# A gated attention and mixture-of-experts block: adding expert results into the output itself, and taking each tile's token column straight from the list of places

**Profile.** The page is one execution under the profiler, slowest core; times in us unless marked ns, Lnnn a source line. Parts: engine busy times, 40 slices in busy tenths (PEclk is TensorE's granted clock), DMA queues, the critical chain, the costliest instruction groups (busy, mean ns, idle before and its releaser), DMA issues.

```text
span 1085.3 us, 27728 instructions
## 1 busy us (share of the span) xinstructions
PE 931.6 (86%) x6044; PEld 779.2 (72%) x6045; DVE 720.2 (66%) x1835; ACT 642.2 (59%) x1541; POOL 595.3 (55%) x569
## 2 busy tenths in 40 slices
PE   4799795979798784149999999999999999999990
PEld 4566573757566542049999999999999999999990
DVE  7777776787767725607666776767676677666650
ACT  4587584757576462116666676666666666666650
POOL 5221334344444446635776676766767667677651
PEclk9799897989798986559999999999999999999996
DMA  3202202020101001527989999999999999999776
GB/s 115 76 1 67 83 6 88 0 86 21 42 21 43 31 14 41 166 66 169 230 183 218 211 219 211 204 218 207 220 218 202 223 201 225 206 203 192 130 128 177
DMA packets 68737, 145.53 MB, mean 134 GB/s; under 512 B 13104, under 2 KB 15664, under 8 KB 68560
## 3 DMA queue, kind: packets, MB, share of 16 engines
q0 software_dynamic: 36928, 79.56, 37.8%
q1 hardware_dynamic: 31760, 65.39, 18.6%
HBM read 96.57 MB, written 52.00 MB: 137 GB/s over the span
## 4 chain that ended last, share of the span: by engine, by line
PE 53%; POOL 2%; issue 1%; DMA 1%; ACT 0%; DVE 0%; POOLq 0%; ACTq 0%
PE s_max L863 9%; PE s_max L867 9%; PE s_max L872 9%; PE s_exp L887 7%; PE s_exp L891 6%; PE t_ps L849 6%; PE s_exp L889 3%; PE o_ps L855 3%; POOL places L527 2%; DMA acc<-q_stage,add_idx 0%; DMA probs<-expert_rows,tile_tokens 0%; PE tq_ps L840 0%; DMA token_of<-places 0%; POOL acc L582 0%; PE tk_ps L835 0%
## 5 line engine op out<-in xcount | busy, mean ns | idle before, releaser
L582 POOL DMA_INDIRECT acc<-q_stage,add_idx x144 | 227.8, 1582 | 136.8 <-DMA acc<-q_stage,add_idx 94.6
L579 POOL DMA_INDIRECT probs<-expert_rows,gather_idx x142 | 165.4, 1165 | 55.0 <-issue 41.5
L1169 DVE TENSOR_REDUCE maxima<-s_max 128x2 f32<-128x512 f32 x240 | 156.4, 687 | 42.6 <-PE s_max L678 31.8
L962 ACT ACTIVATE probs<-s_exp 128x512 f32<-128x512 f32 x256 | 144.1, 608 | 64.2 <-PE s_exp L695 62.8
L527 POOL DMA_INDIRECT places<-token_of_row,place x128 | 125.8, 983 | 49.8 <-issue 37.5
L1037 ACT CAST xT_hi<-t_ps 128x512 fp32r<-128x512 f32 x146 | 85.8, 588 | 110.2 <-PE t_ps L849 107.6
L1452 DVE CAST hT_hi<-o_ps 128x256 fp32r<-128x256 f32 x144 | 60.8, 422 | 119.3 <-PE o_ps L855 119.3
L872 PE MATMUL s_max<-qT,xT_lo 128*128 (+1 forms) x580 | 138.2, 360 | 0.0
L1068 ACT ACTIVATE q_stage<-s_exp,w_tok x144 | 99.2, 689 | 61.8 <-PE s_exp L891 61.6
L695 PE MATMUL s_exp<-qT,kT 128*128 128x512 f32 x256 | 111.8, 486 | 23.2 <-DMA qT<-maxT 15.5
L863 PE MATMUL s_max<-qT,xT_hi 128*128 (+1 forms) x580 | 126.8, 341 | 0.8 <-ACT xT_hi L1037 0.8
(11 more groups left out here) (182 smaller groups left out, 1623.7 us busy)
## 6 DMA issues: line engine op xcount, KB each, us to landing
w_gu<-in_L_ffn_w_gate SPq DMA_DIRECT2D x32, 384.0 KB
w_gu<-in_L_ffn_w_up SPq DMA_DIRECT2D x32, 384.0 KB
w_dn<-in_L_ffn_w_down SPq DMA_DIRECT2D x32, 256.0 KB
w_dn<-in_L_ffn_w_down SPq DMA_DIRECT2D x64, 128.0 KB
expert_rows<-rows_sb SPq DMA_DIRECT2D x8, 544.0 KB, 2.8
x_in<-in_x SPq DMA_DIRECT2D x8, 512.0 KB, 4.9
x_res<-in_x SPq DMA_DIRECT2D x8, 512.0 KB, 4.4
acc<-x SPq DMA_DIRECT2D x8, 512.0 KB, 3.3
```

The costliest lines, as they stand in the source:

```text
L579: pool.indirect_dma_start(xg[slot], None, rows_d, bass.IndirectOffsetOnAxis(tokens.bitcast(U32), 0)).then_inc(x_got[slot], 16)
L582: pool.indirect_dma_start(acc_d, bass.IndirectOffsetOnAxis(tokens.bitcast(U32), 0), y[slot], None, compute_op=ALU.add).then_inc(y_sent[slo ...
L962: act.activation(probs[j % 2][:, c, half * 2 * S:(half + 1) * 2 * S], s_exp[half], ACT.Exp, scale=SCORE_SCALE).then_inc(sexp_free, 1)
L1169: dve.tensor_reduce(maxima[:, c, 4 * j + 2 * i:4 * j + 2 * i + 2], banks[u % len(banks)][:, :].rearrange("p (a s) -> p a s", a=2), AX.X, A ...
```

**Starting point.**

| what | value |
|---|---|
| measured time, median of three | 1084.31 us |
| profiled execution, its own time | 1087.0 us |
| profiled execution, span | 1085.3 us |
| TensorE (PE) busy | 931.6 us, 86% |
| VectorE (DVE) busy | 720.2 us, 66% |
| ScalarE (ACT) busy | 642.2 us, 59% |
| GpSimd (POOL) busy | 595.3 us, 55% |
| mean granted TensorE clock | 0.919 of full speed |

**Task.**

```python
x = x + tanh(g_xattn) * attention(layernorm(x), ctx, ctx)
n = layernorm(x)                                  # 2048 tokens x 512
probs = softmax(n @ router_w.T)                   # 32 experts
rw, sel = top_k(probs, 8); rw = rw / sum(rw)
for e in range(32):                               # widths 512 -> 192 -> 512
    w_e = sum(where(sel == e, rw, 0), axis=-1)
    acc += (silu(n @ w_gate[e]) * (n @ w_up[e])) @ w_down[e] * w_e[:, None]
x = x + tanh(g_ffn) * acc
```

**Modification.** The accumulator in device memory goes: the attention result is stored in the output, and the indirect adds of the expert stage go there too, so that the copy at the end is left out. The compacted table goes as well: ScalarE reads two column numbers per tile from a short list, and takes the columns for the gather and for the add from the list of places as it was read back. Since the output has no spare rows, places that no token fills are turned, for the add, into a token in the same partition that does not use the expert (a padding row's weight is zero); which token that is, is gathered with four small VectorE operations in each round and finished after the last. In the last attention round the batch before it is routed one head group earlier and its places are made in head group 6; GpSimd's scatters are put in another order there. The weights of the first two experts are loaded and split earlier.

```diff
-        acc_d = nc.dram_tensor("acc", [ROWS, D], F32, kind="Internal").ap()
+        out_rows = out.rearrange("b s d -> (b s) d")
...
+        token_of = sb("token_of", [P, COLS + 1])
+        add_to = sb("add_to", [P, COLS + 1], I32)
...
+        ROUTE_AT = {False: {("X", 0): 3, ("X", 1): 4, ("L", 0): 5, ("R", 0): 7},
+                    True: {("X", 0): 2, ("X", 1): 3, ("L", 0): 4, ("R", 0): 6}}
...
+                if r.tail_only:
+                    loaded(1)
+                    sp.sem_inc(w_ready, 1)
...
+                if r.last:
+                    load_expert(0, 0)
+                    load_expert(1, 1)
...
-            load_expert(0, 0)
-            load_expert(1, 1)
+            rounds(sp, body)
             with sp.Fori(1, E // 2) as n:
                 for slot in range(2):
 
                     sp.wait_ge(gu_split, n * 2 + (slot - 1))
                     sp.wait_ge(dn_split, n * 2 + (slot - 1))
                     load_expert(n * 2 + slot, slot)
-
-
-            sp.wait_ge(moe_done, 1)
-            out_rows = out.rearrange("b s d -> (b s) d")
-            for n in range(COPIES):
-                rows = slice(n * T // COPIES, (n + 1) * T // COPIES)
-                sp.dma_start(out_rows[rows, :], acc_d[rows, :]).then_inc(out_done, 16)
-            sp.wait_ge(out_done, COPIES * 16)
...
+                if r.last:
+                    scatter(b - 2, q, range(SC * TOP_K))
+                    add_x(b, q, r.m, 0)
+                    add_x(b, q, r.m, 1)
+                    scatter(b - 1, 1 - q, range(per))
+                    add_x(b, q, r.m, 2)
+                    add_x(b, q, r.m, 3)
+                    scatter(b - 1, 1 - q, range(per, SC * TOP_K))
+                    return
                 for g in range(GROUPS):
...
-            pool.wait_ge(tiles_ready, 1)
-            hold(pool, pool_hold)
-
-            def gather(slot, tokens):
+
+            def gather(slot):
+                tokens = gather_idx[:, slot:slot + 1]
...
-                pool.indirect_dma_start(acc_d, bass.IndirectOffsetOnAxis(tokens.bitcast(U32), 0), y[slot], None,
+                pool.indirect_dma_start(out_rows, bass.IndirectOffsetOnAxis(tokens.bitcast(U32), 0), y[slot], None,
...
+                if i in (0, 3):
+                    pool.wait_ge(idx_ready, 1 if i == 0 else 2)
+                hold(pool, pool_hold)
+                gather(i % 4)
...
-            pool.sem_inc(moe_done, 1)
...
-            for c in range(2):
-                m = pe.matmul(tq_ps[:, c * P:(c + 1) * P], vals_wide[:, c * P:(c + 1) * P], ident[:, :],
-                              start=True, stop=True)
             m.then_inc(lists_ps, 1)
 
-            pe.wait_ge(places_back, 16)
-            for c in range(COL_PARTS):
-                m = pe.transpose(tk_ps[:, c * P:(c + 1) * P], token_of[:, c * P:(c + 1) * P], ident[:, :])
-            m.then_inc(turned_ps, 1)
-            pe.wait_ge(chosen_ready, 1)
-            pe.wait_ge(turned, 1)
-            for c in range(COL_PARTS):
-                m = pe.matmul(tq_ps[:, 0:TILE_COLS], tokens_T[:, c * P:(c + 1) * P],
-                              chosen[:, c * TILE_COLS:(c + 1) * TILE_COLS], start=(c == 0), stop=(c == COL_PARTS - 1))
-            m.then_inc(tiles_ps, 1)
+            pe.wait_ge(unserved_ready, 1)
+            pe.transpose(tq_ps[0:E, 0:P], unserved[:, :], ident[:, :]).then_inc(unserved_ps, 1)
+            pe.wait_ge(unserved_wide, 1)
+            pe.transpose(tk_ps[:, 0:E], unserved_T[:, :], ident[0:E, 0:E]).then_inc(unserved_back, 1)
...
                 if r.tail_only:
+                    split_gu_hi(0)
+                    split_dn_hi(0)
                     evac_rows(r.t("X", 0), 0)
                     evac_rows(r.t("X", 1), 1)
+                    split_gu_hi(1)
                     router_exp(b - 1)
                     return
...
+            def column_of(i):
+                at = slice(i, i + 1) if isinstance(i, int) else bass.ds(i, 1)
+                return act.value_load(lists[0:1, at], min_val=0, max_val=COLS)
+
+
+            def take_weights(i, e, ahead):
                 act.copy(w_tok[:, bass.ds(i & 3, 1)], x_ring[:, bass.ds((i & 3) * XW + (e + D), 1)])
-                act.copy(gather_idx[:, bass.ds(i & 3, 1)], tile_tokens[:, bass.ds(i + 4, 1)]).then_inc(wtok_ready, 1)
+                act.copy(gather_idx[:, bass.ds(i & 3, 1)], token_of[:, bass.ds(ahead, 1)]).then_inc(wtok_ready, 1)
...
-                e = expert_of(i + 2)
+                e, ahead, column = expert_of(i + 2), column_of(i + 6), column_of(i)
                 rows_hi(i + 2)
                 silu(i + 1, other)
-                take_weights(i + 2, e)
+                take_weights(i + 2, e, ahead)
                 act.wait_ge(y_open, i + 1)
-                act.copy(add_idx[:, bass.ds(slot, 1)], tile_tokens[:, bass.ds(i, 1)])
+                act.copy(add_idx[:, bass.ds(slot, 1)], add_to[:, bass.ds(column, 1)])
                 act.wait_ge(y_full, i + 1)
                 act.wait_ge(wtok_ready, i + 1)
...
-            split_gu_hi(0)
-            split_dn_hi(0)
-            split_gu_hi(1)
-            act.wait_ge(turned_ps, 1)
-            act.copy(tokens_T, tk_ps[:, :]).then_inc(turned, 1)
             act.wait_ge(lists_ready, 1)
-            act.wait_ge(tiles_ready, 1)
+            act.wait_ge(idx_ready, 2)
             rows_hi(0)
-            take_weights(0, 0)
+            take_weights(0, 0, column_of(4))
             rows_hi(1)
-            take_weights(1, 0)
+            take_weights(1, 0, column_of(5))
             silu(0, 0)
+            act.wait_ge(adds_ready, 1)
...
+                wait(dve, place_ready, b + 1)
+                for c in range(SC):
+                    step(dve.tensor_scalar(unserved_in[:, c, :], mask[:, c, :], 0.5, token[:, c:c + 1],
+                                           ALU.is_lt, ALU.mult))
+                settle()
+                for c in range(SC):
+                    step(dve.tensor_tensor(unserved[:, :], unserved[:, :], unserved_in[:, c, :], ALU.max))
+                    settle()
...
                 if r.tail_only:
+                    split_gu_lo(0, 0)
+                    split_gu_lo(0, 1)
+                    split_dn_lo(0)
...
-                        if j == 5:
+                        at = ROUTE_AT[r.last]
+                        if j == at["L", 0]:
                             route(b - 1, 1 - q, r.t("L"))
-                        if j == 6:
+                        if j == at["L", 0] + 1:
                             route_top(b - 1, 1 - q)
-                        if j == 7:
+                        if j == at["R", 0]:
                             add_ranks(b - 1, 1 - q, r.t("R"))
+                            if r.last:
+                                place_ranks(b - 1, 1 - q)
                 if not r.last:
                     take_max(b + 1, KV_HEADS - 1)
...
-                if not r.first:
+                if not r.first and not r.last:
                     place_ranks(b - 1, 1 - q)
...
-            dve.wait_ge(place_ready, B)
+            dve.sem_inc(unserved_ready, 1)
...
-                step(dve.tensor_scalar(vals_wide[:, c * P:(c + 1) * P], zeros[:, 0:P], tile_vals[:, c, 0:1], None,
-                                       ALU.add))
...
-            for c in range(COL_PARTS):
-                step(dve.tensor_scalar(chosen[:, c * TILE_COLS:(c + 1) * TILE_COLS], tq_ps[:, 0:TILE_COLS],
-                                       col_no[:, c:c + 1], None, ALU.is_equal))
-            step(dve.tensor_scalar(pad_token[:, :], tq_ps[:, 0:TILE_COLS], float(COLS), spare_no[:, 0:1], ALU.is_ge,
-                                   ALU.mult))
...
-            split_gu_lo(0, 0)
-            split_gu_lo(0, 1)
-            split_dn_lo(0)
             split_gu_lo(1, 0)
-            dve.wait_ge(tiles_ps, 1)
-            dve.tensor_tensor(tile_tokens[:, :], tq_ps[:, 0:TILE_COLS], pad_token[:, :], ALU.add).then_inc(tiles_ready, 1)
-            dve.wait_ge(tiles_ready, 1)
+
+            dve.wait_ge(unserved_ps, 1)
+            step(dve.tensor_reduce(unserved_top[:, :], tq_ps[0:E, 0:P], AX.X, ALU.max))
+            settle()
+            dve.tensor_scalar(unserved_T[:, :], zeros[0:E, 0:P], unserved_top[:, 0:1], None,
+                              ALU.add).then_inc(unserved_wide, 1)
+            dve.wait_ge(unserved_back, 1)
+            step(dve.scalar_tensor_tensor(out=unserved_in[:, 0, :], in0=unserved[:, :], scalar=0.0, in1=tk_ps[:, 0:E],
+                                          op0=ALU.is_equal, op1=ALU.mult))
+            settle()
+            step(dve.tensor_tensor(unserved[:, :], unserved[:, :], unserved_in[:, 0, :], ALU.max))
+            settle()
+            step(dve.tensor_scalar(unserved[:, :], unserved[:, :], -float(S), 0.0, ALU.add, ALU.max))
+            settle()
+            step(dve.tensor_copy(add_to[:, COLS:COLS + 1], unserved[:, E - 1:E]))
+            step(dve.tensor_scalar(unserved_in[:, 1, :], unserved[:, :], spare_no[:, 0:1], None, ALU.subtract))
```

(155 more changed lines are left out.)

4 lines of the change are left out of this document (removed).

**Predicted.** The prediction took the hand-over, set by GpSimd, and the end as stretches hanging on neither attention nor expert matmuls. Its sum was 1084.3 - 12.5 (hand-over) - 16.8 (end copy) + 3 (VectorE operations) = 1058.0 us, range 1051 to 1066.

**Effect.** New time over old: 1.037, so slower.

The changed kernel takes 1125.23 us (median of four runs, 1121.76 to 1127.63), against 1084.34 us for the kernel before in the same series (median of four). The ratio is 1.037, with a 95% interval of 1.0337 to 1.0403: slower by 40.9 us. The profiled execution took 1126.03 us, with a span of 1123.9 us, 38.6 us more than before.

The account below looks back on a forecast made before the run.

Parts of the forecast that it names:

- the two loads: ScalarE, each expert tile: two register loads gained, counted as nothing because ScalarE waits 0.94 us there for the transposes.
- its way to slower: Expert tiles: loads or padding rows added into real rows lengthen about 142 tiles by 0.22 us, 31 us; slower 0.02.
- The rival about the adds: Expert stage: adds into the output or onto padding rows are slower; without loads, stage stays near 624 us, time near 1125.
- The four VectorE operations a round: Between token update and statistics, VectorE without idle: four small operations cost 0.5 us for six rounds, 3 us.
- The hand-over: From routing to the first expert tile, set by GpSimd: first gather at about 463 us, some 12.5 us earlier.
- The part behind the scatters: Scatters' end to first gather: read-back 4.4 us with its wait, and one small copy with hand-overs, 1 us.
- The part of the scatters: GpSimd's last sixteen scatters: 19.9 us from 444.40 before; after, from about 437.5 to near 457.5 us.
- The end: After the last sums land: adding into the output removes the copy from 1068.48 to span end 1085.3, saving 16.8 us.

**Why the prediction was wrong.**

The main cause: two register loads that ScalarE gained in each of 144 expert tiles. The changed kernel took 1125.2 us instead of 1084.3, and its expert stage 623.8 us instead of 581.6, 42.2 us more. With the two loads alone added to the kernel before, their values unused, it took 1127.3 us, 41.2 us over the 1086.1 us of the kernel before in the same series. With them alone left out of the changed kernel (and with them the choice of rows), it took 1080.4 us, the stage 580.4 us.

- **The step that failed.** The prediction set the two loads against 0.94 us that ScalarE's eviction of the transposed rows waited in a tile, and counted nothing. It looked at the idle time of the engine and gave the loads no price on the engine's sequencer, the part that works through its instructions. A load of this kind occupies the sequencer for 0.6 us (280 ns for the load at the median, the rest register arithmetic and a check, and single loads of up to 1.1 us), so two need about 1.2 us, more than the 0.94 us; and one such load was already there. With three, one pass of ScalarE's tile loop took 4.1 us in the chain (503.0 to 507.1 us), and from one eviction to the next it was 4.28 us on the mean, 0.29 us more than the 3.99 us before. The prediction named this as its way to slower, 0.22 us a tile, and gave it a chance of 0.02. The price of a load stood in the trace of before, where the loop has one (285 ns at the median, 971 at the most, for the load's record).
- **It behaves as a threshold.** With one of the two added loads left out (and with it the choice of the rows to gather), the kernel took 1089.3 us against 1086.1 for the kernel before and the stage 589.7 us: the first load costs the stage 8 to 9 us (against the kernel before, and against the changed kernel with neither load), the second 34. This fits a sequencer whose pass stays, with one load more, mostly under the time of TensorE's tile, and with two does not.
- **The rival about the adds fell.** Adding into the output, with the padding sent to real rows, was the other suspect. Without the loads the adds still went to the output, though to rows of a constant table, and the stage was as short as before (580.4 us). The kernel with one load kept the padding's adds, and its stage was 8.1 us longer than before, load included, so nothing near the 42.2 us is left for them. And the kernel before slowed down with the loads while its adds stayed in the accumulator.
- **The four VectorE operations a round were under-priced.** The prediction counted 3 us for all rounds; the rounds became 12.6 us longer. With the operations left out for the first four of the batches, the kernel gained 14.0 us and the last transpose of maxima came 13.0 us earlier; without the loads the same omission gained 9.9 us (1070.6 instead of 1080.4). Per round it is 1.9 to 2.8 us over all traces, not 0.5. They stand between the token update and the statistics of the next normalisation, in a chain where VectorE has no idle: in one round the stretch from the token update to the normalised rows grew from 5.8 to 7.0 us, and TensorE's wait for the first maxima of the next round from 1.89 to 3.18 us. Where the rest of a round's growth arises was not isolated.
- **The hand-over was shortened, by half of what was forecast.** The forecast was 12.5 us from the places of the last batch to the first gather; it was 6.3 us (32.7 instead of 39.0). The part behind the scatters came out as forecast: the table's transposes and multiplication are gone, and from the end of the scatters to the first gather it is 5.5 us instead of 11.2. The part of the scatters was misread. The prediction took it that GpSimd was busy with the batch before until 444.4 us, and that the last sixteen scatters need 19.9 us from their start. In fact the first of the sixteen went out at 439.1 us, 2.6 us after its places were ready, and what followed was a pause of 4.4 us among the sixteen, which took 25.2 us. The changed kernel kept the pause, 5.6 us, and its sixteen took 26.2 us; they start 1.0 us after their places, so 1.6 us were gained there and not 6.9. With the third expert's weights held back the pause was 3.05 us, so the weight transfers make under half of it; what makes the rest was not found.
- **The end.** The copy into the output is gone, as forecast, but the stretch from the last eviction to the end shrank by 11.1 us, not 16.8. The forecast took off everything behind the copy's start, as if the span ended when the sums have landed; in the changed kernel it runs on for 5.9 us after the last bytes, with nothing on any engine, where before it was about 2 us after the copy's last bytes. What fills it was not tried.

With the loads and the four operations of four batches taken out, a kernel that also leaves out which rows are gathered and added took 1070.6 us, 15.6 us under the kernel before in its series. So the forecast gains exist, at 17.4 (6.3 and 11.1) of the 29.3 us forecast, and the two costs covered them.

**What to carry to other kernels.**

Idle time of an engine before an instruction is not free time of its sequencer: before adding register loads, dynamic addresses or branches to a loop, add up the sequencer's own records over one pass and compare the sum with the loop's bottleneck. A price that is not yet in the sum can often be read from an instruction of the same kind that the loop already has. Small operations put at the boundary of two rounds cost what the chain behind them makes of them, here two to three times their busy time; put them where that engine waits.

**What the runs showed of the hardware that was not expected.**

- A load of one number from on-chip memory into a register of ScalarE took 0.6 us of its sequencer with its arithmetic: 272 ns at the least, 280 at the median and 1085 at the most for the load's record alone. The next loads and instructions wait behind it.
- A TensorE that is held up shows as busy: in the expert stage its busy time rose from 580 to 609 us with the same number of matmuls at the same granted clock of 0.99, and the wait appears on ScalarE ("issue") and on VectorE, which waited 134.3 instead of 28.5 us for the same operation.
- GpSimd paused for 5.59 us between two indirect scatters that waited for nothing in the profile (5.46 to 5.95 us in five traces); holding back weight transfers cut this to 3.05 us.
- After the last bytes of GpSimd's adds had landed, the span ran on for 5.9 us with no engine busy and no transfer; where a copy issued by SyncE came last, it was about 2 us.
